# Two engines copy the sums, and two small jobs move into the builds of a deformable convolution kernel

**Profiler page.** The page is one execution under the profiler, slowest core; times in us unless marked ns, Lnnn a source line. Parts: engine busy times, 40 slices in busy tenths (PEclk is TensorE's granted clock), DMA queues, the critical chain, the costliest instruction groups (busy, mean ns, idle before and its releaser), DMA issues.

```text
span 433.8 us, 19098 instructions
## 1 busy us (share of the span) xinstructions
PE 402.1 (93%) x7707; PEld 341.6 (79%) x7707; DVE 319.0 (74%) x897; ACT 315.9 (73%) x387; POOL 110.3 (25%) x241
## 2 busy tenths in 40 slices
PE   4878999999999999999987899999999999999970
PEld 4755788888888888888865698888888888898860
DVE  4658977777888777776428888877777777777435
ACT  2537777878888888877726788888888888877735
POOL 6202422222222222217001422222222213210000
PEclk9999999999999999999999999999999999999995
DMA  6300433322111222222000231332222222223005
GB/s 216 89 2 17 74 55 50 49 46 46 34 33 35 46 46 46 48 39 40 2 3 3 57 62 39 46 48 46 46 46 46 46 43 44 45 45 40 2 3 193
DMA packets 59402, 20.78 MB, mean 48 GB/s; under 512 B 51680, under 2 KB 59184, under 8 KB 59360
## 3 DMA queue, kind: packets, MB, share of 16 engines
q1 hardware_dynamic: 54464, 17.73, 20.8%
q0 software_dynamic: 4896, 2.43, 2.2%
HBM read 3.28 MB, written 2.10 MB: 12 GB/s over the span
## 4 chain that ended last, share of the span: by engine, by line
PE 86%; DVE 5%; DMA 3%; ACT 2%; SPq 1%; issue 1%; DVEq 0%; ACTq 0%
PE acc_ps L688 57%; PE z_ps L662 14%; PE build_ps L646 7%; PE side_ps L608 3%; DMA moved<-conv_sb 1%; DMA xs<-in_x 1%; PE side_ps L597 1%; ACT raw L518 1%; SPq L268 1%; PE acc_ps L553 1%; PE build_ps L543 1%; DVE bstats L781 1%; PE side_ps L586 1%; DVE feats L901 0%; ACT S L464 0%
## 5 line engine op out<-in xcount | busy, mean ns | idle before, releaser
L688 PE MATMUL acc_ps<-S,Z 64*64 64x256 f32 x4608 | 291.2, 377 | 1.3 <-ACT S L464 0.9
L688 PEld LDWEIGHTS acc_ps<-S,Z 64*64 64x64 f32 x4608 | 220.6, 133 | 37.4 <-issue 7.0
L457 ACT ACTIVATE S<-build_ps,minus 128x1024 f32<-128x1024 f32 x190 | 201.2, 1110 | 44.2 <-PE build_ps L646 44.2
L662 PE MATMUL z_ps<-wz,xflat 64*64 64x192 f32 x1536 | 107.0, 325 | 0.0
L662 PEld LDWEIGHTS z_ps<-wz,xflat 64*64 64x64 f32 x1536 | 82.8, 132 | 4.5 <-issue 0.4
L450 ACT ACTIVATE Z<-z_ps 128x768 f32<-128x768 f32 x96 | 78.0, 813 | 5.4 <-PE z_ps L662 5.4
L915 DVE TENSOR_SCALAR S<-build_ps 128x512 f32<-128x512 f32 x96 | 65.9, 686 | 18.2 <-PE build_ps L646 16.0
L268 POOL DMA_DIRECT2D moved<-conv_sb x140 | 70.5, 511 | 21.9 <-POOL conv_sb L357 15.8
L646 PE MATMUL build_ps<-feat_rows,cst 64*64 64x512 f16 x576 | 68.7, 379 | 1.1 <-ACT feat_rows L484 1.1
L917 DVE TENSOR_SCALAR S<-build_ps 128x512 f32<-128x512 f32 x96 | 65.3, 680 | 0.0
L922 DVE COPY raw<-acc_ps 128x256 f32 (+1 forms) x32 | 13.6, 424 | 66.3 <-PE acc_ps L688 66.3
(11 more groups left out here) (105 smaller groups left out, 274.6 us busy)
## 6 DMA issues: line engine op xcount, KB each, us to landing
xs<-in_x SPq DMA_DIRECT2D x4, 512.0 KB, 6.9
out<-raw SPq DMA_DIRECT2D x7, 256.0 KB, 2.5
moved<-conv_sb POOLq DMA_DIRECT2D x56, 11.2 KB, 1.7
moved<-conv_sb SPq DMA_DIRECT2D x56, 11.2 KB
moved<-conv_sb POOLq DMA_DIRECT2D x56, 11.3 KB, 1.6
wz<-in_dcn_w POOLq DMA_DIRECT2D x2, 288.0 KB, 4.7
feat_rows<-feats SPq DMA_TRANSPOSE x30, 3.7
moved<-conv_sb SPq DMA_DIRECT2D x28, 12.0 KB
```

Source lines behind the costliest of these rows:

```text
L457: act.activation(S[:, (parity + b) % 2, half, 0:ACT_TAPS, :], build_ps[:, 0:ACT_TAPS, :], ACT.Relu, bias=minus2[:, :], scale=1.0 if half = ...
L662: mm = pe.matmul(z_ps[halves[c], i, h * BLOCK_COLS:(h + 1) * BLOCK_COLS], xflat[parity][halves[i], pixels], wz[halves[i], layer, h, b * BL ...
L688: mm = pe.matmul(acc_ps[halves[i], g, 0:HW], Z[halves[g], slot, i, half, j * C:(j + 1) * C], S[halves[g], slot, half, j, :].rearrange(by_i ...
```

**Old kernel.**

| | us |
|---|---|
| median of three runs | 436.92 |
| lowest, highest | 436.37, 439.23 |
| the profiled execution | 435.63 |
| its span, first to last instruction | 433.8 |
| TensorE busy | 402.1 |
| VectorE busy | 319.0 |
| ScalarE busy | 315.9 |
| GpSimd busy | 110.3 |

**Task.**

```python
# x: (32, 64, 16, 16) float32; x = group_norm_by_least_similar_channel(x) first
off1 = make_offset(conv3x3(x, tm1_w, tm1_b), conv3x3(x, tr1_w, tr1_b))
out  = deform_conv(x, off1, dcn1_w)          # 9 taps, bilinear samples at learned places
out  = relu(batchnorm(out, bn1_g, bn1_b))    # mean and variance over all 32 images
off2 = make_offset(conv3x3(out, tm2_w, tm2_b), conv3x3(out, tr2_w, tr2_b))
out  = deform_conv(out, off2, dcn2_w)
out  = batchnorm(out, bn2_g, bn2_b)
return relu(out + x)
```

**Modification.** ScalarE copies bank 1 of the sums to a new buffer `lower_sums` while VectorE copies bank 0 to `raw`; VectorE then adds the two in SBUF. The first `sample` of the next pair waits for the two copies and no longer for the sum. `build` can be given a part of its six products, and their order is new: first the four with row half different from column half, then the two others. In a pair's body the places now stand between the first four and the last two products of build 1, and the convolution between those of build 2 (in pair 1 it stays in front). On ScalarE `pad` moves to the front of the next pair's body, followed by the copy of the sums, and `copy_taps` goes between copy_Z 1 and rectify 2. SyncE and GpSimd write out all 16 pairs. VectorE no longer waits for the copy of the convolution before it reads the places, except in pairs 0 and 1.

```diff
+        lower_sums = sb("lower_sums", [P, HW])
...
 # SyncE, and the same on GpSimd
-                for_pairs(sp, first, body)
+                for t in range(PAIRS):
+                    body(first + t, t % 2, t)
...
 # ScalarE
+            def keep_sums(T):
+
+                wait(act, sampled, BLOCKS * (T + 1))
+                wait(act, raw_ready, T)
+                act.activation(lower_sums[:, :], acc_ps[:, 1, 0:HW], ACT.Copy).then_inc(lower_kept, 1)
...
                     last = index == PAIRS - 1
-                    if index is None or 0 < index < PAIRS - 3:
+                    if index is None or 1 < index < PAIRS - 3:
+                        pad(T + 3, 1 - parity, T + 3 - first, layer)
+                    if index != 0:
+                        keep_sums(T - 1)
+                    if index == 1:
                         copy_taps(T + 3, layer)
                     rectify(T, parity, 1)
...
                         copy_Z(T, parity, 1)
+                        if index is None or 1 < index < PAIRS - 3:
+                            copy_taps(T + 3, layer)
                         rectify(T, parity, 2)
                         copy_Z(T, parity, 2)
-                    if index is None or index < PAIRS - 4:
+                    if index == 0:
                         pad(T + 4, parity, T + 4 - first, layer)
...
                 for_pairs(act, first, body)
-
+                keep_sums(first + PAIRS - 1)
...
 # TensorE
-            def build(T, parity, b, layer, is_first=False):
+            def build(T, parity, b, layer, is_first=False, products=range(6)):
...
-                for j, r, c in ((0, 0, 0), (0, 0, 1), (2, 1, 0), (2, 1, 1), (1, 0, 1), (1, 1, 0)):
+                for n in products:
+                    j, r, c = ((0, 0, 1), (2, 1, 0), (1, 0, 1), (1, 1, 0), (0, 0, 0), (2, 1, 1))[n]
                     mm = pe.matmul(build_ps[halves[c], j, :], masks[j % 2][halves[r], halves[c]],
                                    feat_rows[halves[r], parity, b * SLICES:(b + 1) * SLICES, :], start=True, stop=True)
-                mm.then_inc(built, 1)
+                if products[-1] == 5:
+                    mm.then_inc(built, 1)
...
                 if b == 0:
-                    wait(pe, raw_ready, T)
+                    wait(pe, upper_kept, T)
+                    wait(pe, lower_kept, T)
...
-                    if index is None or index < PAIRS - 3:
+
+                    if index == 1:
                         conv_taps(T + 3, 1 - parity, layer, T + 1)
+                    build(T, parity, 1, layer, products=range(4))
                     if index is None or index < PAIRS - 2:
                         places_of_taps(T + 2, layer)
-                    build(T, parity, 1, layer)
+                    build(T, parity, 1, layer, products=range(4, 6))
                     weigh(T, parity, 1, layer)
                     sample(T, parity, 0)
-                    build(T, parity, 2, layer)
+                    build(T, parity, 2, layer, products=range(4))
+                    if index is None or 1 < index < PAIRS - 3:
+                        conv_taps(T + 3, 1 - parity, layer, T + 2)
+                    build(T, parity, 2, layer, products=range(4, 6))
                     weigh(T, parity, 2, layer)
                     sample(T, parity, 1)
...
 # VectorE
-                dve.tensor_copy(raw[:, t, :], acc_ps[:, 0, 0:HW]).then_inc(first_sums, 1)
-                wait(dve, first_sums, T + 1)
-                dve.tensor_tensor(raw[:, t, :], raw[:, t, :], acc_ps[:, 1, 0:HW], ALU.add).then_inc(raw_ready, 1)
+                dve.tensor_copy(raw[:, t, :], acc_ps[:, 0, 0:HW]).then_inc(upper_kept, 1)
+                wait(dve, upper_kept, T + 1)
+                wait(dve, lower_kept, T + 1)
+                dve.tensor_tensor(raw[:, t, :], raw[:, t, :], lower_sums[:, :], ALU.add).then_inc(raw_ready, 1)
...
-                        features(T + 2, FIRST_OPS, layer, index is None or index < PAIRS - 3)
+                        features(T + 2, FIRST_OPS, layer, index == 1)
```

More of the change, by code:

```diff
@@ L237, in program @@
         wz_ready = sem("wz_ready")
-        first_sums = sem("first_sums")
+        upper_kept = sem("upper_kept")
+        lower_kept = sem("lower_kept")
         raw_ready = sem("raw_ready")
@@ L387, in body @@
                         flatten(T + 2, parity)
-                for_pairs(pool, first, body)
+                for t in range(PAIRS):
+                    body(first + t, t % 2, t)
         @block.scalar
@@ L631, in places @@
                 mm.then_inc(places_done, 1)
-            def build(T, parity, b, layer, is_first=False):
[L635 to L642, removed]
-                for j, r, c in ((0, 0, 0), (0, 0, 1), (2, 1, 0), (2, 1, 1), (1, 0, 1), (1, 1, 0)):
+            def build(T, parity, b, layer, is_first=False, products=range(6)):
+                if products[0] == 0:
+                    if is_first:
+                        wait(pe, rows_by_act, layer + 1)
+                        wait(pe, rows_by_dve, 2 * layer + b)
+                    elif b == 0:
+                        wait(pe, feats_turned, turned(T, layer))
+                    wait(pe, S_by_act, HALVES * (BLOCKS * T + b))
+                    wait(pe, S_by_dve, HALVES * (BLOCKS * T + b))
+                    pe.sem_inc(pe_gate, 1)
+                for n in products:
+                    j, r, c = ((0, 0, 1), (2, 1, 0), (1, 0, 1), (1, 1, 0), (0, 0, 0), (2, 1, 1))[n]
                     mm = pe.matmul(build_ps[halves[c], j, :], masks[j % 2][halves[r], halves[c]],
                                    feat_rows[halves[r], parity, b * SLICES:(b + 1) * SLICES, :], start=True, stop=True)
-                mm.then_inc(built, 1)
+                if products[-1] == 5:
+                    mm.then_inc(built, 1)
             def weigh(T, parity, b, layer, is_first=False):
```

**Outcome.** Faster: a run takes 0.99% less time than it did.

The changed kernel takes 432.23 us (median of 20 runs; the kernel before took 436.67 in 20 runs beside it), a ratio of 0.9901 with an interval of 0.9881 to 0.9922. Forecast were 431.4 us and a ratio near 0.987. The profiled execution took 431.37 us against 435.63 before, 4.26 less, where the sum of the prediction said 5.5.

The account below looks back on a forecast made before the run. TensorE's array quarters were taken to bound the kernel, the off-diagonal ones standing idle. Terms -4.3 - 1.3 + 0.1 = -5.5 us took the profiled 435.63 to 430.1; with the median 1.29 higher, 431.4 us, range 429.5 to 433.

Parts of the forecast that it names:

- What fills the pair: TensorE's pair: off-diagonal quarters idle 0.44 us of 11.476, 0.38 behind convolution and places, 0.05 waiting for the sums.
- Splitting the builds, 22 x 0.196 = -4.3: Pairs 2 to 12 of each layer: places and convolution beside build products make diagonal quarters the bound, 11.28 us a pair.
- The split copy, 1.46 to 1.05-1.10 and 6 x 0.22 = -1.3: Between pairs: shorter wait from sample's end to the next sample; pairs 13 to 15 fall from 11.25 to 11.03-11.05 us.
- The 0.05 to be lost at each end of a layer: At a layer's end the add still follows a copy, so 0.05 us is lost twice, 0.1 in all.
- the wait stays away: Split copy in the 22 pairs: no further gain, but its wait of at most 1.10 us stays under the diagonal's 1.34.
- The taps moved "at nothing": Convolution's taps copied 3 us later in the pair: needed 6.4 us after the copy, slack 0.6 to 1.9, cost 0.
- the third rival: TensorE at the places: taps landing over 6.4 us after the copy stall it; at 6.85 time is 441.3; chance 0.06.
- SyncE and GpSimd without loops, 0: Written-out pairs on both engines save some register instructions nobody waits for within the taps' slack: 0 us.
- ScalarE sets the pair: Weigh waits for copy_Z of block 2; slack 0.04 us; 0.1 late gives 433.6 us, 0.2 gives 435.7; chance 0.30.
- Products keep their order: TensorE's split builds: products never pass earlier waiting ones, pair 11.72 us, time 441.1 us; chance 0.04.

Follow-up runs that it names:

- the copy alone: Kernel before, with only the split copy of the sums (ScalarE copies bank 1), places and convolution where they were: ratio 0.9958, median 434.34 us.
- The build's old order: Changed kernel with the split builds' six products in the order of before, cut after the fourth: ratio 1.0001.
- the places alone: Changed kernel, with VectorE copying and adding both banks again as before: ratio 1.0028, median 438.13 us.
- the kernel with loops: Changed kernel with the loops of SyncE and GpSimd kept: ratio 0.9936, profiled execution 431.87 us.
- the fastest kernel here: Changed kernel with the convolution, its copy, mask and taps left where they were before: median 428.61 us, ratio 0.9826 against the kernel before.
- nine transfers moved: Changed kernel with the nine weight transfers at the start issued by SyncE instead of GpSimd: ratio 0.9922.
- the small operation on ScalarE: Changed kernel with one more 128x1 ScalarE operation between the convolution's copy and the next rectify: 435.54 us, one execution.
- the second of the changed kernel: Changed kernel run again unchanged, beside the kernel with the convolution left in front: 434.00 us, ratio 0.9933.

**Why the prediction was right, and where it was not.**

**What fills the pair: right.** Off-diagonal quarters that stand still at the opening because convolution and places come first. The steady pair was forecast at 11.28 and measured at 11.24, the last ones at 11.03 and 11.01. With the copy alone the hole of the quarters stays and a steady pair takes 11.41 to 11.44; with the places inside the build as well it goes, and the pair takes 11.24, also where the convolution stays in front and, but for 0.03 us, where ScalarE comes 0.10 later. The build's old order doesn't count as evidence, since it delays ScalarE too. What the prediction passed over is that before, the two limits of a looped pair lay 0.05 apart: the wait for the sums set 11.47, which it still does with the places alone, and the quarters about 11.42, which the copy alone leaves. It took the 11.25 at the end of a layer for the same wait; there, behind the loop, the wait is 0.21 shorter.

**Splitting the builds, 22 x 0.196 = -4.3: the mechanism right, the sum not reached.** A steady pair gained 0.23, more than the forecast 0.196; spacings known to two digits leave room for that. By intervals the 22 pairs gave 3.15 us. Two things are in that. The hole took 1.98 and one early pair of layer 1 some 0.27 (11.51; not traced). Against that the second interval of each layer came at 11.00 and gained 0.45, which I had not counted; I didn't pursue why.

**The split copy, 1.46 to 1.05-1.10 and 6 x 0.22 = -1.3: right.** Measured 1.04 and 1.22 in all. ScalarE's copy takes 0.38, not the 0.47 that I took from the convolution's copy with a bias; in steady pairs VectorE's add then waits for nothing. The 0.05 to be lost at each end of a layer is too small to be read: from the last copy of layer 1 to the first of layer 2 it is 28.13 us (before 28.06), from the last of layer 2 to the end of the span 13.44 (before 13.71). The condition in the prediction ("the wait stays away") was the weighty part: without the split copy the split builds gain nothing between looped pairs.

**The taps moved "at nothing": the step that failed.** The slack was sized well. The taps are wanted 96.01 - 89.33 = 6.68 us after ScalarE's copy starts, 6.2 after it ends (forecast 6.4); in a usual pair GpSimd's last issue starts at about 90.84 + 4/5 x 2.52 = 92.86 and, with 1.9 us to land, is in at 94.8, which makes a slack of 1.2, an estimate. What I mis-sized was the worst case: I took the landing of 2.99 in the first pair for it. The table of waits of the kernel before has a row that I passed over,

```profile
POOL moved L268 <- issue: 2.9, 1, 2.9
```

one wait of GpSimd for nothing that the profile shows, among the taps, which cost nothing as long as they had more time. With 2.94 in the sum the answer would have been 2.94 - 1.2 = 1.7 us lost, once. The table of after, from 340 to 365 us, shows who pays:

```profile
PE side_ps L624 <- DMA moved<-conv_sb: 1.4, 1, 1.4
```

This is the third rival, places that wait for taps, in one pair of 22 instead of all. Landing 7.9 us after the copy's end (360.52 against 352.61) it is beyond the 6.4 from which it was said to decide. With 1.98 given back, the 4.26 of the profiled execution would be 6.24, beyond the forecast's 5.5; that the total came out near it is in part two errors that cancel.

**SyncE and GpSimd without loops, 0:** right in the pairs, as the kernel with loops shows; below a few tenths of a per cent it stays open.

**ScalarE sets the pair: not here, but close.** The slack was worked out as 0.04. Delays of 0.10 and 0.31 on ScalarE cost 0.00 to 0.03 and 0.21 a pair, which makes it about 0.1. Not much was missing: one more operation of 0.4 us on ScalarE brought it about, a small one did not yet.

**Products keep their order: refuted.** Places start at 96.01 while build products that stand before them start at 96.17, and the pair is 11.24, not 11.72. The Trainium skill's rule (TensorE: Matmul & The Clock Gate, "The mechanism"), that matmuls keep program order in start and end, is not what this trace shows for products on different quarters.

**What to carry to other kernels.**

Two causes that fill the same idle stretch have to be taken away together: here, between looped pairs, either alone was worth 0.00 to 0.05 us a pair, both 0.23. Before work is moved later, its slack is to be held against the longest stall that its issuing queue shows anywhere in the execution, even where that stall costs nothing now; it is in the table of waits, as one row with a count of 1. And of a change with several moves each is worth trying alone: leaving out the one that gained nothing gave the fastest kernel here. An experiment that is to separate two causes must leave the other cause's times alone: the old product order seemed to touch only the quarters and moved ScalarE's hand-off by 0.2 us.

**What the runs showed of the hardware.**

GpSimd pauses once for 2.93 to 2.94 us ahead of its 129th tap, in every kernel here that issues 140 of them, and not where it issues 126 or 112. What it does in that time no run shows.

TensorE's clock can fall for a moment at the start of layer 2. With the build's old order, TensorE is busy only 6.76 of the 10 us there, and one of its waits, 1.5 us, is for nothing that the profile shows; after that stretch the view by windows (us, busy time and instructions by engine, granted clock, share of the DMA engines, GB/s) reads

```profile
240.00:250.00 10.00, 6.76 (x124) 5.40 (x120) 7.05 (x21) 5.27 (x7) 3.16 (x7) 1.00 0.50 54
...
250.90:254.30 3.40, 3.40 (x43) 2.88 (x43) 3.20 (x10) 3.18 (x4) 2.03 (x5) 0.50 0.68 134
```

The clock is granted at half (1.2 GHz) for 3.4 us. The sample that begins in it takes 3.69 us for its 48 products, where one of the changed kernel's steady pairs takes 2.59. Three other profiles have such a stretch there: that with nine transfers moved, that with the small operation on ScalarE, and the second of the changed kernel; its first has not. What brings it about no run tells. Since such stretches come in some executions, whole times of single ones say less than the pairs, and I read pairs.
